# Output projection and channel mixing of an attention layer: two stages against one stage with channels in column groups

### Which function is being tuned?

```python
b, c, h, w = 2, 8, 256, 512
# o: attention output, (b, c, h, w)
m = jnp.einsum('bcgw,cfg->bcfw', o, Wo) + bo[None, :, :, None]      # project: per channel a 256x256 matrix
z = conv1x1(m, o_conv_w) + o_conv_b[None, :, None, None]            # mix: 8x8 over the channels
x1 = x + z                                                          # residual; its statistics feed the next layer
```

### What was edited?

One stage replaces the two. A unit is one batch and 32 of the 256 features, of all 8 channels, so there are 16 units. In a unit the projection of a channel gives 32 rows, and four channels go to the four 32-partition column groups of one PSUM bank; a half is four channels, a unit has two halves. Wo comes already turned from the host, so the transposes and their copies are gone. ScalarE adds the bias twice, into a rounded high part and into a full copy; GpSimd subtracts for the low part. Mixing multiplies 128x128 matrices over (channel, feature) pairs with three products (high-high, high-low, low-high) in the rounded float32 type, 12 matmuls a unit. VectorE adds bias and residual and takes statistics, and ScalarE's queue stores. Weights and attention output stay in SBUF; the DRAM array between the stages is gone. The program calls `project_mix` where it called the two functions.

The host reorders four small inputs ahead of the launch:

```diff
+        elif name == "L0_conv_Wo":
+            a = a.reshape(C, H // DH, DH, FH, P).transpose(4, 1, 0, 3, 2)
+        elif name == "L0_conv_bo":
+            a = a.reshape(2, C // 2, H // DH, DH).transpose(1, 3, 2, 0).reshape(P, H // DH * 2)
+        elif name == "L0_conv_o_conv_w":
+            a = a.reshape(C, C).transpose(1, 0)
+        elif name == "L0_conv_o_conv_b":
+            a = a.reshape(C, 1)
```

More of the change, by code:

```diff
@@ L154, in shape_tables @@
             tap[o + t, o, t] = 1.0
-    same_row = np.repeat(np.eye(ROWS, dtype=np.float32), C, 0)
+    same_rows = np.tile(np.eye(DH, dtype=np.float32), (P // DH, 1))
+    half_group = np.zeros((P, B * GROUPS), np.float32)
+    for p in range(P):
+        for k in range(B * GROUPS):
+            half_group[p, k] = float(p % (C // 2) // CPG == k % 2)
     group_of = np.zeros((P, B * GROUPS), np.float32)
@@ L159, in shape_tables @@
             group_of[p, b * GROUPS + (p % C) // CPG] = 1.0
-    return {"rope": rope, "tap": tap, "same_row": same_row, "group_of": group_of,
+    return {"rope": rope, "tap": tap, "same_rows": same_rows, "half_group": half_group, "group_of": group_of,
             "sphere": SPHERE_COEFS, "eye": np.eye(P, dtype=np.float32)}
@@ L899, in _ @@
             sp.wait_ge(rope_in, 16 * HEADS // FH)
[L902 to L915, removed]
+def project_mix(nc, ctx, x, ad, wo, bo, ocw, ocb, x1, tab, t_out):
[16 more added lines that the diff above has]
+    y = g.sb("y", [P, 2, 2, W])
+    own = g.sb("own", [P, B * GROUPS])
+    avg = g.sb("avg", [P, P])
+    st = g.sb("bn", [P, B, 2, NQ, 6])
+    mv = g.sb("mv", [P, B, 2, 2])
+    mvg = g.sb("mvg", [P, 2, B, GROUPS])
+    pm = g.ps("m", [P, 2, 2, W])
+    pz = g.ps("z", [P, 2, 2, W])
+    TERMS = ((0, 0), (0, 1), (1, 0))
+    c_in, w_in, o_in = g.sem("c_in"), g.sem("w_in"), [g.sems(f"o_in{b}_", 2) for b in range(B)]
[6 more added lines that the diff above has]
+        return a[n // NQ, half * CQ:(half + 1) * CQ, q * RQ:(q + 1) * RQ, :].rearrange("c r w -> r c w")
     with nc.Block() as block:
@@ L918, in _ @@
         def _(sp):
[L919 to L929, removed]
+            def load_weights(q):
+                sp.dma_start(wt[:, q].rearrange("p c k f -> p (c k f)"), wo[:, q].rearrange("p c k f -> p (c k f)")).then_inc(w_in, 16)
@@ new lines, in _ @@
+            load_values(0, 0)
+            sp.dma_start(bias[:, :, :].rearrange("p q k -> p (q k)"), bo).then_inc(c_in, 16)
+            for k in range(2):
+                sp.dma_start(wr[:, k], ocw[k * CQ:(k + 1) * CQ].unsqueeze(1).broadcast_to([CQ, RQ, C])).then_inc(c_in, 16)
+                sp.dma_start(cb[:, k:k + 1], ocb[k * CQ:(k + 1) * CQ].unsqueeze(0).broadcast_to([RQ, CQ, 1])).then_inc(c_in, 16)
+            sp.dma_start(same[:, :], tab["same_rows"]).then_inc(c_in, 16)
+            sp.dma_start(own[:, :], tab["half_group"]).then_inc(c_in, 16)
@@ new lines, in _ @@
+            load_values(0, 1)
[8 more added lines that the diff above has]
+                load_residual(n)
+        @block.tensor
+        def _(pe):
+            def project(n):
[7 more added lines that the diff above has]
+                        pe.wait_ge(o_in[b][half], 16 * CQ)
+                    for k in range(FH):
+                        for c in range(CQ):
+                            ins = nc.tensor.matmul(pm[c * RQ:(c + 1) * RQ, n % 2, half], wt[:, q, half * CQ + c, k], O[:, b, half * CQ + c, k],
+                                                   start=(k == 0), stop=(k == FH - 1))
+                ins.then_inc(projected, 1)
[7 more added lines that the diff above has]
+                    for half in range(2):
+                        for a, v in TERMS:
+                            ins = nc.tensor.matmul(pz[:, n % 2, out], wkp[a][:, half, out], mp[v][:, n % 2, half],
[6 more added lines that the diff above has]
+                mix(n)
@@ new lines, in _ @@
+        @block.scalar
+        def _(act):
+            def store(n):
[16 more added lines that the diff above has]
+            store(NN - 1)
+            for p in range(2):
+                act.wait_ge(y_out[p], NN // 2 * 16 * 2)
@@ L931, in _ @@
         @block.gpsimd
         def _(pool):
[L933 to L971, removed]
+            nc.gpsimd.memset(avg[:, :], 2.0 / P).then_inc(avg_set, 1)
[4 more added lines that the diff above has]
+                nc.gpsimd.tensor_tensor(mp[1][:, n % 2], mf[:, n % 2], mp[0][:, n % 2].bitcast(F32), ALU.subtract).then_inc(m_low, 1)
@@ L973, in _ @@
         @block.vector
         def _(dve):
-            for b in range(B):
[L976 to L985, removed]
@@ L988, in mix_channels @@
[L988 to L1041, removed]
-                        ins = nc.tensor.matmul(pm[:, p, b], wk[:, :, :].rearrange("p r c -> p (r c)"), m[:, p, b], start=True, stop=True)
-                    ins.then_inc(done[p], 1)
-        @block.gpsimd
-        def _(pool):
-            nc.gpsimd.memset(avg[:, :], 1.0 / (CPG * ROWS)).then_inc(avg_set, 1)
-        @block.vector
-        def _(dve):
-            dve.wait_ge(c_in, 16 * (C + 3))
-            nc.vector.tensor_tensor(wk[:, :, :], same[:, :].rearrange("p (r o) -> p r o", o=1).broadcast_to([P, ROWS, C]),
-                                    wr[:, :].rearrange("p (o c) -> p o c", o=1).broadcast_to([P, ROWS, C]), ALU.mult).then_inc(built, 1)
-            for p in range(2):
-                dve.sem_inc(y_out[p], 16)
-            with dve.Fori(0, NB // 2) as i:
-                for p in range(2):
-                    dve.wait_ge(done[p], i + 2)
-                    dve.wait_ge(r_in[p], (i + 1) * 16 * B)
-                    dve.wait_ge(y_out[p], i * 16 * B + 16)
-                    for b in range(B):
-                        nc.vector.scalar_tensor_tensor(out=y[:, p, b], in0=pm[:, p, b], scalar=cb[:, 0:1], in1=r[:, p, b],
-                                                       op0=ALU.add, op1=ALU.add).then_inc(summed[p], 1)
-                    for b in range(B):
-                        dve.wait_ge(summed[p], i * B + b + 1 + B)
-                        nc.vector.bn_stats(st[:, b, bass.ds(i * 2 + p, 1)].rearrange("p o s -> p (o s)"), y[:, p, b]).then_inc(stat, 1)
-            dve.wait_ge(stat, B * NB)
-            for b in range(B):
-                nc.vector.bn_aggr(mv[:, b], st[:, b].rearrange("p k s -> p (k s)")).then_inc(aggr, 1)
-            dve.wait_ge(aggr, B)
-            for k in range(2):
-                nc.vector.tensor_copy(mvg[:, k], mv[:, :, k:k + 1].broadcast_to([P, B, GROUPS])).then_inc(aggr, 1)
-            dve.wait_ge(aggr, B + 2)
-        @block.scalar
-        def _(act):
-            with act.Fori(0, NB // 2) as i:
-                for p in range(2):
-                    act.wait_ge(summed[p], i * B + 2 * B)
-                    for b in range(B):
-                        act.dma_start(rows(x1, b, i * 2 + p), y[:, p, b]).then_inc(y_out[p], 16)
-            for p in range(2):
-                act.wait_ge(y_out[p], NB // 2 * 16 * B + 16)
@@ new lines, in _ @@
+            dve.wait_ge(c_in, 16 * 7)
+            for k in range(2):
+                nc.vector.tensor_tensor(wk[:, k].rearrange("p o f c -> p o (f c)").rearrange("p o (f c) -> p o f c", c=CQ),
+                                        same[:, :].rearrange("p (u f v) -> p u f v", u=1, v=1).broadcast_to([P, 2, RQ, CQ]),
+                                        wr[:, k].rearrange("p (o u c) -> p o u c", o=2, u=1).broadcast_to([P, 2, RQ, CQ]), ALU.mult).then_inc(built, 1)
+            dve.wait_ge(built, 2)
@@ new lines, in _ @@
+            dve.wait_ge(stat, 2 * NN)
+            for b in range(B):
+                for half in range(2):
+                    nc.vector.bn_aggr(mv[:, b, half], st[:, b, half].rearrange("p k s -> p (k s)")).then_inc(aggr, 1)
+            dve.wait_ge(aggr, 2 * B)
+            for k in range(2):
+                src = mv[:, :, :, k:k + 1].broadcast_to([P, B, 2, GROUPS // 2])
+                nc.vector.tensor_copy(mvg[:, k].rearrange("p b (h g) -> p b h g", h=2), src).then_inc(aggr, 1)
+            dve.wait_ge(aggr, 2 * B + 2)
@@ L1717, in program @@
     ad = dram("attended", (B, C, H, W))
-    od = dram("projected", (B, C, H, W))
     xd = dram("polar_rows", (B, 2 * ROWS, C, 2 * W))
@@ L1745, in program @@
                     attention(nc, c2, b, Q, rope, ad, eye)
-        with ExitStack() as c2:
-            project_out(nc, c2, ad, io["L0_conv_Wo"], io["L0_conv_bo"], od, eye)
         t1 = g.stat_tiles("1")
         with ExitStack() as c2:
-            mix_channels(nc, c2, io["x"], od, io["L0_conv_o_conv_w"], io["L0_conv_o_conv_b"], x1, tab, t1)
+            project_mix(nc, c2, io["x"], ad, io["L0_conv_Wo"], io["L0_conv_bo"], io["L0_conv_o_conv_w"], io["L0_conv_o_conv_b"], x1, tab, t1)
         t2 = g.stat_tiles("2")
```

### What did one profiled run look like?

One profiled execution on the slowest core, in us unless ns is written; L12 is line 12 of the kernel. 1 busy time (PEld: TensorE's weight loads), 2 busy tenths in 40 slices (PEclk: granted clock), 3 DMA queues, 4 the chain that ended last, 5 costly groups with the idle time before them and its releaser, 6 DMA issues. The chain is left out here.

```text
span 2548.0 us, 36715 instructions
## 1 busy us (share of the span) xinstructions
PE 2156.3 (85%) x13004; PEld 1459.6 (57%) x13004; DVE 1430.3 (56%) x2157; ACT 949.1 (37%) x1763; POOL 987.6 (39%) x684
## 2 busy tenths in 40 slices
PE   1984869999796999978349999999999976996898
PEld 1873844444384444433117787787778754764676
DVE  3443456777445677732343444444454447996995
ACT  1220005555400555530004554444454424541552
POOL 2220034767105467601002233233233227781894
PEclk9997978999996999989769999999999988997999
DMA  5562940111093011016683424333433309744882
GB/s 182 197 213 100 247 116 26 46 39 43 30 249 101 26 39 51 30 59 217 196 292 132 153 85 151 136 117 118 152 127 108 121 36 250 200 133 138 225 216 74
DMA packets 155568, 329.40 MB, mean 129 GB/s; under 512 B 25362, under 2 KB 41490, under 8 KB 147218
## 3 DMA queue, kind: packets, MB, share of 16 engines
q1 hardware_dynamic: 124978, 276.33, 35.2%
q10 hardware_dynamic: 28160, 43.00, 5.3%
q0 software_dynamic: 2304, 8.39, 0.9%
HBM read 234.69 MB, written 80.38 MB: 124 GB/s over the span
## 5 line engine op out<-in xcount | busy, mean ns | idle before, releaser
L862 DVE TENSOR_REDUCE at_nm<-at_ps_a 128x1 f32<-128x512 f32 x512 | 326.3, 679 | 178.5 <-PE at_ps_a L716 178.5
L1277 DVE TENSOR_TENSOR ml_f_low<-ml_f,ml_f_high 128x512 fp32r<-128x512 f32 x128 | 177.1, 1384 | 378.1 <-ACT ml_f_high L1252 378.1
L1326 POOL TENSOR_TENSOR ml_ht_low<-ml_hf,ml_ht_high 128x512 fp32r<-128x512 f32 x128 | 166.0, 1297 | 532.7 <-ACT ml_hf L1249 532.7
L806 ACT ACTIVATE at_pt<-at_ps_c 128x512 f32<-128x512 f32 x512 | 277.9, 595 | 231.8 <-PE at_ps_c L733 231.8
L1248 ACT ACTIVATE ml_ht_high<-ml_ps_h,ml_b1t 128x512 fp32r<-128x512 f32 x128 | 88.2, 689 | 365.6 <-PE ml_ps_h L1187 316.2
L1198 PE MATMUL ml_ps_o<-ml_f_high,ml_ht_high 128*128 128x512 f32 x512 | 201.2, 393 | 21.2 <-DVE ml_f_low L1277 12.1
L557 PE MATMUL cv_ps_pc<-at_taps,cv_z 128*128 128x96 f32 x1248 | 155.2, 284 | 64.7 <-DMA cv_z<-z_scratch 63.4
L1187 PE MATMUL ml_ps_h<-ml_xt_high,ml_f_high 128*128 128x512 f32 x512 | 202.9, 396 | 3.6 <-DVE ml_xt_low L1287 3.6
L1187 PE MATMUL ml_ps_h<-ml_xt_high,ml_f_low 128*128 128x512 f32 x512 | 200.3, 391 | 0.0
L1198 PE MATMUL ml_ps_o<-ml_f_high,ml_ht_low 128*128 128x512 f32 x512 | 200.2, 391 | 0.0
L1187 PE MATMUL ml_ps_h<-ml_xt_low,ml_f_high 128*128 128x512 f32 x512 | 200.1, 391 | 0.0
(11 more groups left out here) (216 smaller groups left out, 5266.2 us busy)
## 6 DMA issues: line engine op xcount, KB each, us to landing
ml_f<-in_L_conv_fc_weight SPq DMA_DIRECT2D x64, 1024.0 KB, 4.8
cv_z<-z_scratch SPq DMA_DIRECT2D x104, 384.0 KB, 7.5
z_scratch<-pj_z SPq DMA_DIRECT2D x64, 384.0 KB, 2.3
at_ts<-at_q SPq DMA_DIRECT2D x64, 256.0 KB, 2.5
sa_xw<-x SPq DMA_DIRECT2D x36, 256.0 KB, 4.5
sb_xw<-x SPq DMA_DIRECT2D x36, 256.0 KB, 4.7
pj_x<-in_x SPq DMA_DIRECT2D x4, 2048.0 KB, 15.7
attended<-at_osb SPq DMA_DIRECT2D x32, 256.0 KB, 2.0
```

Of the source, the lines that this page charges most:

```text
L806: nc.scalar.activation(pt[:, t, h], ps_c[:, e % RING], ACT.Exp).then_inc(emptied, 1)
L862: nc.vector.tensor_reduce(nm[:, g % 2, t, h:h + 1], ps_a[:, e % RING], AX_X, ALU.max, negate=True).then_inc(maxed, 1)
L1277: nc.vector.tensor_tensor(f2p[1][:, s % 2], f2[:, s // CH % 2, s % CH], f2p[0][:, s % 2].bitcast(F32), ALU.subtract).then_inc(f2_low, 1)
L1326: nc.gpsimd.tensor_tensor(hT[1][:, s % 2], hf[:, s % 2], hT[0][:, s % 2].bitcast(F32), ALU.subtract).then_inc(h_low, 1)
```

### What were the times without the change?

| what | before |
|---|---|
| time of the profiled execution | 2549.68 us |
| its span in the profile | 2548.0 us |
| mean granted TensorE clock | 0.929 of full speed |
| TensorE matmul busy | 2156.3 us (85%) |
| VectorE, ScalarE, GpSimd busy | 1430.3, 949.1, 987.6 us |
| `mix_channels`: mean add of the residual and mean statistics instruction, 128x512 | 746 and 680 ns |
| expert stage: mean ScalarE copy with bias out of PSUM, rounded high part, 128x512 | 689 ns |
| expert stage: mean GpSimd subtraction for the low part, 128x512 | 1297 ns |

### What did the forecast say?

TensorE was taken to bound the merged stage: after a start near 1158 us, 51 us projections, 43 us mixings and about 6 us of tail end it at 1258 us, 60 us sooner; less 9 us, 51 us gained: 2504 us, range 2487 to 2523.

### Faster or slower?

New time over old: 0.987, so faster.

The changed kernel takes 2520.98 us (median of four runs, 2516.72 to 2523.39) against 2553.72 us before (2551.6 to 2555.53): 32.7 us less, a ratio of 0.987 with a 95% interval of 0.9853 to 0.9887. The prediction said 2504 us, range 2487 to 2523. The time lies inside the range, 2 us under its upper end, but the forecast gain of 50 us is larger than the one that came.

The account below looks back on a forecast made before the run.

Parts of the forecast that it names:

- DMA engines are no longer the limit once the first loads are in: Merged stage: about 27.3 MB left to move, 82 us at 331 GB/s, so transfers should stop limiting after the first loads.
- Four column groups run side by side: Projection on TensorE: eight 32-column instructions start 0.86 us before the next eight; a unit's 32 take 3.4 us.
- The strongest way to slower: Projection: column groups following each other make 512 instructions cost 0.45 us each, time about 2665 us; slower had chance 0.04.
- Mixing 2.7 us, a unit 6.1 us: TensorE in the merged stage: 12 rounded float32 matmuls 0.23 us apart cost 2.7 us; with projection, 6.1 us a unit.
- the 9 us that were given back: Merged stage: allowance for a granted clock of 0.81 in mixing and hand-overs between four engines, leaving 51 us gained.
- ScalarE and GpSimd in series are just covered: Merged stage: 2.8 us and 2.6 us, in series 5.4 us, just covered by next unit's projection and the mixing before it.
- The second unit waits for 7.3 MB and starts near 1158 us: Start of merged stage: second unit needs all weights, half the values and two residuals, 22 us of loading.
- The stage ends near 1258 us: End of merged stage: fifteen projections (51 us), sixteen mixings (43 us), about 3 us each of last chain and VectorE; 60 us sooner.
- The step that failed: Whole program: the 51 us gained in the stage was carried over unchanged to a predicted time of 2504 us.

### Why was the prediction right in its direction and range, and gave too large a gain?

The main cause of the gain: one stage of 133.3 us does what two stages of 184.7 us did. The array between them no longer goes to DRAM and back (the kernel before without that trip, its two stages kept, needs 154.1 us for them and 36 us less in all), which is some 31 of the 51 us. That the rest comes from having no second stage to start is argued: with the trip left out TensorE still stood still for 19.6 us at that point. The main cause of what is missing: the expert stage, untouched by the change, became 21.5 us longer, because ScalarE's part of it lies at another place in its instructions and its loop's code is loaded again at both jumps back. The changed kernel with 42 idle semaphore increments on ScalarE, which shift that loop and what ScalarE runs behind it and change nothing else, took 2500.26 us, and with 128 of them 2524.38 us on the same chip. With 42 its gain over the kernel before was 56.9 us; without them it was 32.7 us. That the time still fell inside the range is owed to the width of the range: nothing in the prediction priced the expert stage.

Point by point, each step of the prediction in short words first:

- DMA engines are no longer the limit once the first loads are in: right. They were busy 0.46 in the middle of the stage, after 0.99 in the mixing before.
- Four column groups run side by side, 3.4 us of projection a unit: right that four run side by side, 3.57 us measured with the change of work. The strongest way to slower, column groups that follow each other, did not come; even with the four instructions of a group in a row the unit kept its 3.6 us. The Trainium skill, "TensorEngine Tiling (Array Packing)", section "When to Use Tiling", names fourfold column tiling for a stationary operand of 32 columns; the trace agrees, with 0.11 us an instruction (3.57 us by 32) against 0.45 us for the wide ones before (7.13 us by 16).
- Mixing 2.7 us, a unit 6.1 us: 2.94 us and 6.51 us. Over 16 units the difference is 6.6 us, covered by the 9 us that were given back for the clock and for hand-overs. The clock was not the reason in the middle of the stage, where it was granted in full; from 1158.6 to 1170 us it was 0.87, and the second unit's projection took 5.01 us there.
- ScalarE and GpSimd in series are just covered: right. ScalarE's four copies end 0.4 us before the next projection starts, and GpSimd's 2.39 us never stopped TensorE in the middle.
- The second unit waits for 7.3 MB and starts near 1158 us: it started at 1158.66 us, behind the last weights. The sum itself leads to 1155 us (22 us behind 1133.3 us); the 3 us more stand in no term, so the last microseconds of this hit are luck.
- The stage ends near 1258 us, 9 us later with the allowance: its last statistics were taken at 1267.3 us. The stage's gain was forecast as 51 us and measured as 51.4 us.
- The step that failed is the last one, never written down: the sum ended with the stage, and its gain was taken as that of the program. The rest of the program was held to be unchanged because its code is. It was not: the expert stage gave back 21.5 us. In the profiled executions the second sphere convolution added 4.3 us more. It took 217.8 us with the 42 increments and 223.0 us with the 128, so it may have the same kind of cause; no run here isolates it.

How the expert stage loses: at the end of a pair of experts ScalarE issues its store and jumps back. In the kernel before it goes on 1.7 us later. In the changed one it goes on after 10.2 us: two packets of 8192 bytes of code start in between, at 1488.0 and 1490.8 us, next to a weight load of 1 MB and other transfers, and a third follows at 1493.1 us. Its wait is 17.0 us instead of 8.5 us, twice, which is 17 of the 21.5 us. TensorE stands still from 1485.1 us to 1496.0 us. While it does so its granted clock falls from 1.00 to 0.50 (the lower level, 1.2 GHz) and stays there until 1499.4 us, so the first 3.4 us of work behind the wait run at that level (second row: window and length in us, busy time and count of PE, PEld, DVE, ACT and POOL, granted clock, DMA share, GB/s):

```profile
1496.00 0.79 PE L1200 MATMUL ml_ps_o<-ml_f_high,ml_ht_high 128*128 128x512 f32 x1 [10.90 <-DVE ml_f_low L1279]
```

```profile
1489.20:1499.40 10.20, 3.40 (x8) 2.73 (x9) 4.02 (x4) 4.49 (x8) 2.64 (x2) 0.50 0.12 47
```

At the first jump of the kernel before the wait of TensorE is 2.4 us and the clock stays at 1.00. In the changed kernel 3.4 us of work behind the first wait and 2.8 us behind the second run at the lower level; by my estimate that costs some 3 us of the 4.5 us that remain, and no run isolates it.

The Trainium skill, "Runtime: NRT & Kernel Launch", section "Instruction fetch mechanics", says that a taken branch to a target outside the window of code that is held forces a fetch by DMA before execution goes on. The runs agree: no packet of code in the loop when it spans three packets, five a turn when it spans four. The same section of the Trainium skill gives blocks of 16 KiB and a window of two; the instruction queue here moved packets of 8192 bytes, and the boundary of cost lay between three and four of them. Here the measurement decides.

### What carries over to other kernels?

A change to one stage moves the code of the stages behind it; here it moved a loop by 58 instructions of the compiled program. Where an engine has a loop long enough to span several packets of code, look at its waits for "issue" at the jump back and at the packets of the instruction queue there, before and after; here 42 idle instructions on one engine instead of 128 were worth 24 us. And where two stages are joined by a trip through DRAM, leaving it out is not all that merging them can save: here it took 31 us from the two stages, and the merged stage took 20 us less again. So compare the whole of both stages with the whole of the merged one.

### What did the runs show of the hardware that was not expected?

- A loop of some 330 ScalarE instructions (21 KB at 64 bytes each) ran its turns without a code fetch when it began about 34 instructions into a packet of 128, and fetched five packets a turn when it began at 62, 92 or 120. These places are inferred from the times of the packets; the run that was placed by them, to begin at 34, did what they say. ScalarE's wait at the jump back was 5.3 to 8.5 us longer: 13.8 to 14.5 us with one packet in it, 16.5 to 17.0 us with two, instead of 8.5 us with none.
- 128 idle semaphore increments ahead of the loop, a whole packet, left the waits where they were, at 16.5 and 17.0 us; 42 brought them back to 8.5 us.
- Four matmul instructions in a row to the same 32-column group cost no more than an order that changes the group after every two: 0.11 us each in both, with each at least 0.59 us long in the records.
